# Routing pass of a four-layer graph and expert kernel: gate weights stationary, gelu columns moving, four hidden banks, pick and place later

## The diff under test

The logits of a group come out transposed: the gate's weights (128 x 8 for each chunk) are stationary, and the 512 gelu columns of the group move, in four fp32 products. ScalarE copies the 8 x 512 result from PSUM into a new buffer, and four small transpositions bring it back to tokens by experts. The hidden products have four banks. VectorE picks one group later and places two groups later, and TensorE ranks one group later; GpSimd scatters two later. The normalisation of ScalarE moves to the start of its body, its group is nearer by one. The split of the third layer's weights moves from pass B into pass A, since bank 0 is now used. The loops on ScalarE and VectorE are unrolled.

```diff
--- before.py
+++ after.py
@@ -272,6 +272,7 @@
         PROB_Z = b.take(TILES, EXPERTS)
         PROB_E = b.take(TILES, EXPERTS)
         PROB_SUM = b.take(TILES, 1)
+        B_LT = b.take(WIDE)[0:EXPERTS, :]
 
         s_x = Carve(XN3[:, :, :].rearrange("p a b -> p (a b)"))
         S_X = [s_x.take(PER, D) for _ in range(2)]
@@ -351,7 +352,7 @@
             "y", "x1")}
         B = {k: sem("B_" + k) for k in (
             "mv", "veps", "rstd", "nb", "xn", "xT", "xT_hi", "xT_lo",
-            "h", "gelu", "logits", "lg", "step", "onehot", "rank", "pos")}
+            "h", "gelu", "logitsT", "logitsT_out", "logits", "lg", "step", "onehot", "rank", "pos")}
         zeroed, scattered, cleared = sem("B_zeroed"), sem("B_scattered"), sem("B_cleared")
         T = {k: sem("T_" + k) for k in ("ends", "tails", "step", "numbers", "rows", "table", "places", "z", "exp", "prob")}
         S = {k: sem("S_" + k) for k in (
@@ -390,6 +391,8 @@
         def expert_weights(e):
             return WEXP[:, bass.ds(e + L1_PIECE, 1), 0:2 * PIECE].rearrange("p a b -> p (a b)")
 
+
+        HIDDEN_BANK = (0, 3, 5, 6)
 
         NEAR, LATE = 6 * 16, 15 * 16
 
@@ -615,10 +618,12 @@
 
             for n in range(1, 3):
                 ln_power(Group(0, n), "B", B)
-            for n in range(GROUPS):
-                if n + 3 < GROUPS:
-                    ln_power(Group(0, n + 3), "B", B)
-                b_scatter(Group(0, n))
+            for n in range(GROUPS + 2):
+                g = Group(0, n)
+                if g.plus(3).live():
+                    ln_power(g.plus(3), "B", B)
+                if g.plus(-2).live():
+                    b_scatter(g.plus(-2))
 
             def c_gather(g):
                 reached(pool, C["x2"], g.n - 1)
@@ -778,17 +783,24 @@
 
             def b_gelu(g, c):
                 act.wait_ge(B["h"], g.n * CH + c + 1)
+                reached(act, B["logitsT"], g.n)
+                nc.scalar.activation(B_H[:, c], PS[:, HIDDEN_BANK[c], :], ACT.Gelu, bias=FB1[:, c:c + 1], scale=UNSCALE).then_inc(B["gelu"], 1)
+
+            def b_logits_out(g):
+                act.wait_ge(B["logitsT"], g.n + 1)
                 reached(act, B["logits"], g.n)
-                nc.scalar.activation(B_H[:, c], PS[:, 5 + c % 2, :], ACT.Gelu, bias=FB1[:, c:c + 1], scale=UNSCALE).then_inc(B["gelu"], 1)
+                nc.scalar.activation(B_LT, PS[0:EXPERTS, 1, :], ACT.Copy).then_inc(B["logitsT_out"], 1)
 
             def b_body(g):
+                if g.plus(2).live() and g.n > 0:
+                    b_norm(g.plus(2))
+                if g.live():
+                    b_logits_out(g)
                 if g.plus(1).live():
                     for c in range(CH):
                         b_gelu(g.plus(1), c)
                 if g.plus(2).live():
                     b_x_hi(g.plus(2))
-                if g.plus(3).live():
-                    b_norm(g.plus(3))
 
             act.wait_ge(piece_lo, PIECES)
             b_norm(Group(0, 0))
@@ -800,7 +812,8 @@
             for c in range(CH):
                 b_gelu(Group(0, 0), c)
             b_x_hi(Group(0, 1))
-            over_groups(act, b_body, 2, 0, ahead=3)
+            for n in range(GROUPS):
+                b_body(Group(0, n))
 
             act.wait_ge(T["z"], 1)
             nc.scalar.activation(PROB_E, PROB_Z, ACT.Exp).then_inc(T["exp"], 1)
@@ -931,6 +944,9 @@
                 dve.wait_ge(prep_hi, 4)
                 nc.vector.scalar_tensor_tensor(FW1[1][:], S_FW1, SCALE, FW1[0][:], ALU.mult, ALU.subtract)
                 dve.wait_ge(transposed, 1)
+                nc.vector.tensor_scalar(NWT[0][:], PS[:, 0, 0:D], SCALE, None, ALU.mult)
+                dve.drain()
+                nc.vector.scalar_tensor_tensor(NWT[1][:], PS[:, 0, 0:D], SCALE, NWT[0][:], ALU.mult, ALU.subtract)
                 nc.vector.tensor_copy(FB1[:], PS[:, 0, D:D + CH]).then_inc(prep_done, 1)
 
             def late_rows_lo():
@@ -940,10 +956,8 @@
                 dve.wait_ge(prep_hi, 6)
                 rows = slice(LO_ROW, LO_ROW + EXPERTS)
                 nc.vector.scalar_tensor_tensor(EBIAS[rows, :], S_EB[rows, :], SCALE, EBIAS[rows, :], ALU.mult, ALU.subtract)
-                nc.vector.tensor_scalar(NWT[0][:], PS[:, 0, 0:D], SCALE, None, ALU.mult)
                 dve.drain()
-                nc.vector.tensor_copy(WEXP[0:2, 0:EXPERTS, 2 * PIECE:], brow("bd", 0, EXPERTS * D).rearrange("p (e d) -> p e d", d=D))
-                nc.vector.scalar_tensor_tensor(NWT[1][:], PS[:, 0, 0:D], SCALE, NWT[0][:], ALU.mult, ALU.subtract).then_inc(prep_done, 1)
+                nc.vector.tensor_copy(WEXP[0:2, 0:EXPERTS, 2 * PIECE:], brow("bd", 0, EXPERTS * D).rearrange("p (e d) -> p e d", d=D)).then_inc(prep_done, 1)
 
 
             def statistics(tiles, st, mv, ve, s_mv, s_ve, at):
@@ -1085,7 +1099,7 @@
                 lg = LOGITS[:, bass.ds(g.n * PER, PER), :]
                 oh = ONEHOT[g.parity]
                 dve.wait_ge(B["logits"], g.n + 1)
-                nc.vector.tensor_tensor(lg, PS[:, 1, 0:PER * EXPERTS].rearrange("p (a b) -> p a b", b=EXPERTS),
+                nc.vector.tensor_tensor(lg, PS[:, 2, 0:PER * EXPERTS].rearrange("p (a b) -> p a b", b=EXPERTS),
                                         BGB[:, :].unsqueeze(1).broadcast_to(wide), ALU.add).then_inc(B["lg"], 1)
                 dve.wait_ge(prep_done, 4)
                 dve.wait_ge(B["lg"], g.n + 1)
@@ -1107,16 +1121,15 @@
                 nc.vector.tensor_copy(POS[:, at], PLACES[:, at]).then_inc(B["pos"], 1)
 
             def b_body(g):
-                if g.live():
-                    b_pick(g)
+                if g.plus(-2).live():
+                    b_place(g.plus(-2))
+                if g.plus(-1).live():
+                    b_pick(g.plus(-1))
+                if g.plus(3).live():
+                    b_stats(g.plus(3))
+                    ln_shift("B", g.n + 4, B)
                 if g.plus(2).live():
                     b_xlo(g.plus(2))
-                if g.plus(3).live():
-                    b_stats(g.plus(3))
-                if g.live():
-                    b_place(g)
-                if g.plus(3).live():
-                    ln_shift("B", g.n + 4, B)
 
             nc.vector.memset(ZERO, 0.0).then_inc(zeroed, 1)
             nc.vector.tensor_scalar(ONEHOT[0][:, 0], EXPERT_ROW[:], 1.0 / P, None, ALU.mult).then_inc(B["onehot"], 1)
@@ -1127,7 +1140,8 @@
             ln_shift("B", 3, B)
             late_rows_lo()
             b_xlo(g0.plus(1))
-            over_groups(dve, b_body, 2, 0, ahead=3)
+            for n in range(GROUPS + 2):
+                b_body(Group(0, n))
 
 
             step = [0]
@@ -1490,18 +1504,22 @@
 
             def b_hidden(g, c):
                 pe.wait_ge(B["xT_lo"], g.n + 1)
-                reached(pe, B["gelu"], g.n * CH + c - 1)
+                reached(pe, B["gelu"], g.n * CH - CH + c + 1)
                 s = slice(c * P, (c + 1) * P)
-                product(PS[:, 5 + c % 2, :], (FW1[0][:, s], FW1[1][:, s]), (B_XH, B_XL)).then_inc(B["h"], 1)
+                product(PS[:, HIDDEN_BANK[c], :], (FW1[0][:, s], FW1[1][:, s]), (B_XH, B_XL)).then_inc(B["h"], 1)
+
+            def b_logits_transposed(g):
+                pe.wait_ge(B["gelu"], g.n * CH + CH)
+                reached(pe, B["logitsT_out"], g.n)
+                for c in range(CH):
+                    last = nc.tensor.matmul(PS[0:EXPERTS, 1, :], S_WG[:, c], B_H[:, c], start=(c == 0), stop=(c == CH - 1))
+                last.then_inc(B["logitsT"], 1)
 
             def b_logits(g):
-                pe.wait_ge(B["gelu"], g.n * CH + CH)
+                pe.wait_ge(B["logitsT_out"], g.n + 1)
                 reached(pe, B["lg"], g.n)
                 for t in range(PER):
-                    s = slice(t * P, (t + 1) * P)
-                    for c in range(CH):
-                        last = nc.tensor.matmul(PS[:, 1, t * EXPERTS:(t + 1) * EXPERTS], B_H[:, c, s], S_WG[:, c],
-                                                start=(c == 0), stop=(c == CH - 1))
+                    last = nc.tensor.transpose(PS[:, 2, t * EXPERTS:(t + 1) * EXPERTS], B_LT[:, t * P:(t + 1) * P], IDENT[0:EXPERTS, 0:EXPERTS])
                 last.then_inc(B["logits"], 1)
 
             def b_rank(g):
@@ -1516,14 +1534,16 @@
 
             def b_body(g):
                 if g.live():
-                    b_logits(g)
+                    b_logits_transposed(g)
                 if g.plus(1).live():
                     for c in range(CH):
                         b_hidden(g.plus(1), c)
+                if g.live():
+                    b_logits(g)
                 if g.plus(2).live():
                     b_transpose(g.plus(2))
-                if g.live():
-                    b_rank(g)
+                if g.plus(-1).live():
+                    b_rank(g.plus(-1))
 
             pe.wait_ge(A["hT_lo"], TILES)
             b_transpose(g0)
@@ -1532,7 +1552,7 @@
             for c in range(CH):
                 b_hidden(g0, c)
```

(2 more changed lines are left out.)

## What the kernel has to compute

```python
# C = 128, HID = 512, E = 8, xf: 8192 x 128, after a layernorm
H = jax.nn.gelu(xf @ W1 + b1, approximate=False)
probs = jax.nn.softmax((H @ Wg + bg) / TEMP, axis=-1)
assign = jnp.argmax(probs, axis=-1)
for e in range(Wd.shape[0]):
    y = H @ Wd[e] + bd[e]
    sel = (assign == e)[:, None]
    out = out + jnp.where(sel, probs[:, e:e + 1] * y, 0.0)
```

## Where the time went without the edit

| | before |
|---|---|
| median of three runs | 929.73 us |
| profiled execution, its own time | 923.86 us |
| its span in the profile, granted clock | 922.1 us, 0.841 |
| pass B, 242 to 394 us of the span | 152.0 us, granted clock 0.75 |
| busy in it: TensorE, weight loads, VectorE, ScalarE, GpSimd | 144.8, 100.9, 56.9, 70.9, 72.0 us |
| logits products of pass B: 512 records (two for each fp32 product) | 70.5 us |
| three fp16 products of the hidden chunks in it | 33.1 + 33.3 + 32.6 us |

### Its profile

The page is one execution under the profiler, slowest core; times in us unless marked ns, Lnnn a source line. Parts: engine busy times, 40 slices in busy tenths (PEclk is TensorE's granted clock), DMA queues, the critical chain, the costliest instruction groups (busy, mean ns, idle before and its releaser), DMA issues. The chain is left out here.

```text
span 922.1 us, 24891 instructions
## 1 busy us (share of the span) xinstructions
PE 753.2 (82%) x8231; PEld 564.9 (61%) x8231; DVE 576.1 (62%) x1894; ACT 517.1 (56%) x1075; POOL 382.2 (41%) x408
## 2 busy tenths in 40 slices
PE   2899999996789999848999953788874888888882
PEld 1566666664456666625666632566763787888882
DVE  4788888876343433355555525899974465666662
ACT  2777777776454444427777723676752444445541
POOL 4665655653064454520000017877610043444444
PEclk9999999999697666859999975666655898999997
DMA  3811011100000000035767731111001767778881
GB/s 97 228 37 33 19 34 34 34 1 24 1 30 30 23 26 27 33 109 179 241 234 247 241 134 45 39 34 36 26 1 72 287 226 274 291 289 300 301 299 36
DMA packets 99701, 107.25 MB, mean 116 GB/s; under 512 B 18444, under 2 KB 63412, under 8 KB 99640
## 3 DMA queue, kind: packets, MB, share of 16 engines
q1 hardware_dynamic: 94576, 97.28, 31.0%
q0 software_dynamic: 4096, 8.40, 3.1%
q10 hardware_dynamic: 968, 0.79, 0.3%
HBM read 20.71 MB, written 14.16 MB: 38 GB/s over the span
## 5 line engine op out<-in xcount | busy, mean ns | idle before, releaser
L555 POOL TENSOR_TENSOR WORK<-WORK,NEGH 128x4 f32<-128x4 f32 (+1 forms) x144 | 116.1, 810 | 235.9 <-DVE WORK L958 161.2
L627 POOL DMA_INDIRECT WORK<-rows_out,POS x64 | 63.4, 991 | 164.1 <-DMA rows_out<-XN 146.6
L898 ACT ACTIVATE PS<-PS 128x512 f32<-128x512 f32 x64 | 37.9, 592 | 98.3 <-PE PS L1403 98.2
L1189 DVE TENSOR_TENSOR XN<-XN 128x512 f16<-128x512 f32 x72 | 49.9, 692 | 54.8 <-ACT XN L819 54.8
L1401 PE MATMUL PS<-WORK,FW1H 128*128 128x512 f16 x136 | 63.5, 467 | 16.9 <-ACT WORK L782 7.7
L1503 PE MATMUL PS<-SLOT,WORK 128*128 128x8 f32 x512 | 70.5, 278 | 3.2 <-ACT WORK L782 3.0
L613 POOL DMA_INDIRECT rows_in<-XN,POS x64 | 62.4, 975 | 25.3 <-issue 17.2
L1503 PEld LDWEIGHTS PS<-SLOT,WORK 128*128 128x128 f32 x512 | 69.0, 220 | 4.9 <-ACT WORK L782 4.7
L1654 PE MATMUL PS<-CHOSEN,EBIAS 128*128 (+1 forms) x192 | 44.6, 288 | 33.1 <-DMA WEXP<-WEXP 26.5
L765 ACT ACTIVATE WORK<-X,WORK 128x128 f32<-128x128 f32 x128 | 52.6, 489 | 32.4 <-DVE WORK L974 32.3
L1357 DVE TENSOR_TENSOR WORK<-PS,WORK 128x512 f16<-128x512 f32 x64 | 44.0, 688 | 39.5 <-ACT WORK L900 39.5
(11 more groups left out here) (291 smaller groups left out, 2744.9 us busy)
## 6 DMA issues: line engine op xcount, KB each, us to landing
WEXP<-WEXP SPq DMA_DIRECT2D x96, 256.0 KB, 2.4
WORK<-WEXP SPq DMA_DIRECT2D x72, 288.0 KB, 2.5
WORK<-WEXP SPq DMA_DIRECT2D x48, 256.0 KB, 2.5
SLOT<-WEXP SPq DMA_DIRECT2D x48, 256.0 KB, 2.4
XN<-rows_in SPq DMA_DIRECT2D x72, 64.0 KB, 1.8
rows_out<-XN SPq DMA_DIRECT2D x18, 256.0 KB, 2.9
X<-x SPq DMA_DIRECT2D x16, 256.0 KB, 2.8
out<-WORK SPq DMA_DIRECT2D x16, 256.0 KB, 2.5
```

What stands on the lines that cost most here:

```text
L555: nc.gpsimd.tensor_tensor(dst, src, NEGH[:, 0:k], ALU.pow).then_inc(s_out, 1)
L627: nc.gpsimd.indirect_dma_start(out=C_Y[g.parity][:, t], out_offset=None, in_=ROWS_OUT[:, :], in_offset=bass.IndirectOffsetOnAxis(ap=POS[:, ...
L1189: nc.vector.tensor_tensor(S_HL[q.parity][:, c], S_H[:, c], S_HH[q.parity][:, c], ALU.subtract).then_inc(S["h_lo"], 1)
```

## Measured

The edit saved 4.6% of the run time.

The changed kernel takes 886.36 us, the median of four runs (883.34 to 890.43), against 929.25 us before (920.65 to 938.2). The ratio is 0.9544, its 95% interval 0.9487 to 0.9602: 4.6% faster. The profiled execution took 885.73 us, its span is 883.9 us against 922.1, its granted clock 0.878 against 0.841.

The account below looks back on a forecast made before the run. TensorE was taken to set the pace of the routing pass. Fifteen groups at 7.7 us plus last logits of 3.6 give 119 against 152, minus 33; 4 to 5 us given back, net minus 28: 902 us, range 886 to 930.

Parts of the forecast that it names:

- the part that was worked out: Routing pass and its tail: 119 us against 152, minus 33; 4 to 5 us given back; net minus 28.
- fp32 columns would keep the clock up: Routing pass: TensorE streams nearly all the time, so the clock was expected to stay at 2.4 GHz.
- the rival that ends near 1,000 us: Quarter-rate fp32 columns don't hold the clock: logits 7 us, group about 14; chance of any slowdown over 2% was 0.12.
- the logits take as long in either form, 3.6 us: Routing pass: four fp32 products at 0.9 us, 3.6 us a group, hardly less than the old 3.7 to 4.4.
- a group takes 7.7 us: Routing pass: logits 3.6, hidden products 2.6, transpositions and rank product together 7.6 to 7.8 us, against 8.8 or 10.3.
- four banks remove the gelu wait: Hidden products of the routing pass: four banks remove the quick form's 1.48 us wait for the gelu.
- the later pick and place only cost, 4 to 5 us at the end: End of routing pass: two groups of scatters follow the last logits instead of one, plus 4 to 5 us.
- No term for any other pass: The sum counted only the routing pass and the delay before the next pass can read its rows.
- The base: The time of the kernel before, 929.73 us median, from which the net 28 us were subtracted to give 902.

## Looking back

### Why the prediction came out at the edge of its range

The main cause of the gain is TensorE's clock in the routing pass. The old logits, 16 fp32 products of eight moving columns, keep TensorE busy by its records for about 4 us a group and move almost nothing, and the granted clock fell to 0.50 (1.2 GHz) in the hidden products behind them, in all or most of the twelve in 9 groups of 15. With the gate's weights stationary and 512 gelu columns moving it is 0.98 over the whole pass, against 0.75, and TensorE's work in it shrinks from 144.8 to 114.3 us. With the old form of the logits put back alone, all else as changed, the kernel took 925.3 instead of 886.4 us, TensorE busy in 151.2 of 154.0 us at a clock of 0.70.

The second half of the cause is that nothing waits. With the new form alone, in the old order and with two banks, the clock was 0.99 and yet the kernel took 922.2 us: TensorE waited 1.3 us a group for a gelu and 1.1 for the pick. Either half alone gains about 1% (ratios 0.9913 and 0.9906), both together 4.6%. In the traces neither half alone brings the pass behind the routing forward: it begins at 421.0 us before, at 423.4 with the four banks, the late pick and the unrolled loops alone, at 424.4 with the new form alone, and at 389.3 with both. (The traced execution of the kernel before was one of its quick ones, so it is open whether each half gains a few us there.)

The forecast was 902 us, within 886 to 930, and 886.4 was measured, 0.4 us inside the edge. Of the 15.6 us between them 3.7 come from the part that was worked out, where 31.7 us were gained instead of 28. The rest has no term in the sum: 7.3 us in the last pass, and some 5 from a profiled execution that was quicker than the median. Point by point:

- That fp32 columns would keep the clock up, with the opposite as the rival that ends near 1,000 us: right for this kernel, the clock was 0.98, and 0.99 to 1.00 where the banks, the order or both were put back. It is not so under every wait: with the statistics and the shift ahead of the pick it was 0.92, with slow logits behind waits of 1.75 to 2.0 us. In the kernel before, the first hidden products of the pass, behind a wait of 4.7 us, ran at 0.50. The Trainium skill, TensorE: Matmul & The Clock Gate, section Part 1: The HAM clock gate, says that the throttled state is the default and activity releases it; the trace agrees in so far as the clock was low behind this wait. With the old logits put back the clock was 0.70, though TensorE was busy in 151.2 of 154.0 us by its records. The Trainium skill, TensorE: Matmul & The Clock Gate, section HAM oscillation, puts the fall down to idle gaps; here it fell in groups whose only recorded wait was 0.23 us, so the measurement decides: in this kernel no longer gap was needed. That the form of the logits decides is shown. By what property is not: besides the moving columns the weight loads differ, 106.9 us of the pass against 40.9.
- That the logits take as long in either form, 3.6 us: right. From the start of the logits to the first hidden product are 3.53 us.
- That a group takes 7.7 us: too long, it is 7.27. The small transpositions, those of x and the rank product were put at 1.4 us and take 1.04, as each begins while the one before ends. One slow group at the start (9.9 us) gives part of it back: from the first logits to the last are 111.4 us, against 115.5 forecast.
- That four banks remove the gelu wait: the wait is gone, but the banks are only one way to remove it. With two banks put back the changed kernel took 891.2 us, 4.8 more, and the wait was 0.22 us a group, as the normalisation already ran ahead of the gelus. With pick and place in their own group the kernel with four banks took 899.4 us, the one with two (and with the loops as before) 922.2.
- That the later pick and place only cost, 4 to 5 us at the end: this is the step that failed. The cost is there: from the last logits to the first expert product of the next pass are 34.4 us against 32.3, though the last logits themselves took 3.6 instead of 5.75, so 4.3 us. GpSimd's last scatter ends 12.2 us behind the logits; it was 7.9 before, and 8.9 with the new logits and pick and place in their own group, so 3.2 of it belong to the later pick and place. But they also remove a wait of 1.16 us a group for the pick, which the sum had taken as gone without saying by what. With pick, rank, place and scatter back in their own group the kernel took 899.4 us, 13.1 more, and began the pass behind the routing 15.3 us later, so they are worth 13 to 15 us net.
- No term for any other pass: not so. Up to the pass behind the routing 31.7 us were gained, near the 28 forecast. Another 7.3 us lie in the last pass, with unchanged code: 190.1 us before, 182.8 after. It took 188.0 us in the other kernel with the old logits and 182.1 to 183.6 in the other four with the new ones. The granted clock goes with it: in the second to fourth stretch of 27 us of that pass it was 0.85, 0.90 and 0.94 before, 0.94, 0.94 and 1.00 in the other kernel with the old logits, and 1.00 in all of the rest. So it goes with the form of the logits in all seven traces, one execution each; how is open.
- The base: the profiled execution took 923.86 us, 5.9 less than the median of 929.73 from which the 28 us were subtracted. The kernel before, whose clock wavers, took 920.65 to 938.2 us, and its profiled execution was one of the quick ones. The changed kernel took 883.34 to 890.43.

### What to carry to other kernels

Where TensorE is busy by its records and the granted clock is low, look at what it did ahead of the fall. Here these were products with eight moving columns, and it paid to make the operand with few columns the stationary one, although the product then comes out transposed and must be copied and turned back. Such a change shortens only TensorE's work, so list what it will wait for once it is quicker, and move those steps to a later group in the same change; here either half alone was worth 1%, both 4.6%. And a step moved ahead on one engine brings its own wait ahead of all that stands behind it: with the shift ahead of the pick the kernel took 921.1 instead of 899.4 us, a part of it by the clock, which fell behind the longer waits.

### What was not expected of the hardware

- With four fp32 products of 512 moving columns and a stationary operand of only eight columns in each group, the granted clock was 0.98 over 114 us. Such a product is recorded in two parts of 0.59 us each at the higher clock. The eight parts of four products take 3.53 us, 0.44 us a part, twice the spacing of fp16 products of 512 columns (0.22 us).
- ScalarE's copy of 8 partitions by 512 took 0.59 us, as long as its copy of 128 by 512 into fp16 (0.60 us): sixteen times the partitions cost nothing here.
- The changed kernel with the old logits put back had groups of 10.4 us and, right behind them, one of 7.1 us: the clock was 0.67 in the one stretch and 0.92 in the next, with the same instructions and the same waits of 0.23 us. What tips it is not shown.
